# Moving VectorE's eviction of transposed probabilities from chunk 3 to chunk 1 in an attention loop

### What does this kernel compute?

```
q = _fq_sym(q, axis=-1)
k = _fq_sym(k, axis=-1)
v = _fq_sym(v, axis=2)
attn = jnp.einsum('bhqd,bhkd->bhqk', q, k)
attn = jax.nn.softmax(attn.astype(jnp.float32), axis=-1)
attn = _fq_unsigned(attn, axis=-1)
out = jnp.einsum('bhqk,bhkd->bhqd', attn, v)
```

### What does the change do?

The chunk that VectorE evicts becomes chunk 1 instead of chunk 3, and it does so in step 1 instead of step 6. The PSUM banks of chunks 2 and 3 are swapped. TensorE transposes chunks 0 and 1 in step 0, chunk 2 in step 2 and chunk 3 in step 4; the value products move to steps 3, 5, 6 and 7, so all of a slot's are done within that slot. The waits and the flags of the accumulation follow.

```diff
--- before.py
+++ after.py
@@ -683,7 +683,7 @@
     LN_TOP = float(np.log(255.0))
 
     ORDER = (2, 3, 6, 7, 4, 0, 1, 5)
-    BANK = (0, 1, 0, 1)
+    BANK = (0, 1, 1, 0)
     QUARTERS = ((1, 3), (2, 0))
     vmax = v_scale[:, 1, :]
     vs_turned, vs_step, vs_reduced = chip.sem("vs_turned"), chip.sem("vs_steps"), chip.sem("vs_reduced")
@@ -844,10 +844,10 @@
                 if k == 0:
                     pe.wait_ge(exp_done, EXP0 + 2 * g + 2)
                     pe.wait_ge(out_s, OUT0 + 3 * g)
-                elif k == 1 and g:
-                    pe.wait_ge(out_v, g)
-                elif k > 1:
-                    pe.wait_ge(out_s, OUT0 + 3 * g + k - 1)
+                elif k == 2:
+                    pe.wait_ge(out_v, g + 1)
+                elif k == 3:
+                    pe.wait_ge(out_s, OUT0 + 3 * g + 1)
                 for b in range(GB):
                     at = k * SC + b * P
                     last = nc.tensor.transpose(turn[BANK[k]][:, b, :], prob[n % 2][1][:, at:at + P].bitcast(F16),
@@ -855,13 +855,13 @@
                 last.then_inc(turned, 1)
 
             def sums(g, n, k):
-                if k == 3:
+                if k == 1:
                     pe.wait_ge(out_v, g + 1)
                 else:
-                    pe.wait_ge(out_s, OUT0 + 3 * g + k + 1)
+                    pe.wait_ge(out_s, OUT0 + 3 * g + (1, None, 2, 3)[k])
                 for b in range(GB):
                     last = nc.tensor.matmul(outp[n // T][:, n % T, :], probt[k][:, b, :], v_int[n // T][:, EC // P + k * GB + b, :],
-                                            start=False, stop=(k == 3 and b == GB - 1))
+                                            start=False, stop=False)
                 last.then_inc(summed, 1)
 
             def dma_sums(i, g, n, half):
@@ -873,7 +873,7 @@
                     pe.wait_ge(dma_turned[n % 2], DMA0 + 16 * (i * (SLOTS // 2) + n // 2 + 1))
                 for b in range(half * 2 * GB, (half + 1) * 2 * GB):
                     last = nc.tensor.matmul(outp[n // T][:, n % T, :], probt_dma[n % 2][:, b, :], v_int[n // T][:, b, :],
-                                            start=(b == 0), stop=False)
+                                            start=(b == 0), stop=(b == 4 * GB - 1))
                 if half == 1:
                     last.then_inc(dma_summed, 1)
 
@@ -890,21 +890,20 @@
                 g = i * SLOTS + n - 1
                 if c == 0:
                     turns(g, m, 0)
-                    if g:
-                        sums(g - 1, (m - 1) % SLOTS, 3)
-                elif c == 1:
                     turns(g, m, 1)
                 elif c == 2:
+                    turns(g, m, 2)
+                elif c == 3:
                     dma_sums(ii, g, m, 0)
                 elif c == 4:
-                    turns(g, m, 2)
+                    turns(g, m, 3)
                 elif c == 5:
-                    turns(g, m, 3)
-                elif c == 6:
                     sums(g, m, 0)
                     sums(g, m, 1)
+                elif c == 6:
+                    sums(g, m, 2)
+                    sums(g, m, 3)
                 elif c == 7:
-                    sums(g, m, 2)
                     dma_sums(ii, g, m, 1)
 
             def body(i, first, last):
@@ -936,7 +935,6 @@
                 body(i, i == 0, i == PAIRS - 1)
             for c in range(CH):
                 finish_slot(PAIRS, 0, c)
-            sums(HEADS * T - 1, SLOTS - 1, 3)
 
         @block.vector
         def _(dve):
@@ -972,9 +970,9 @@
                                         ALU.mult, ALU.add).then_inc(bias_ready, 1)
 
             def turned_out(g):
-                dve.wait_ge(turned, TURNED0 + 4 * g + 4)
-                dve.wait_ge(summed, SUMMED0 + 4 * (g - 1) + 4)
-                nc.vector.tensor_copy(probt[3][:].bitcast(U16), turn[BANK[3]][:].bitcast(U16)).then_inc(out_v, 1)
+                dve.wait_ge(turned, TURNED0 + 4 * g + 2)
+                dve.wait_ge(summed, SUMMED0 + 4 * (g - 1) + 2)
+                nc.vector.tensor_copy(probt[1][:].bitcast(U16), turn[BANK[1]][:].bitcast(U16)).then_inc(out_v, 1)
 
             def total_sum(head, j):
                 dve.wait_ge(exp_done, EXP0 + 2 * T * (head + 1))
@@ -986,7 +984,7 @@
 
             def output(head, j):
                 dve.wait_ge(inv_step, INV0 + 2 * head + 2)
-                dve.wait_ge(summed, SUMMED0 + 4 * T * (head + 1))
+                dve.wait_ge(dma_summed, DSUM0 + T * (head + 1))
                 dve.wait_ge(o_moved, MOVED0 + head + 1 - 2)
                 nc.vector.tensor_tensor(o_pair[j][:], outp[j], inv[j][:].unsqueeze(2).to_broadcast((P, T, HD)),
                                         ALU.mult).then_inc(o_taken, 1)
@@ -999,7 +997,7 @@
                         if not (last and ahead >= SLOTS):
                             copy(i, ahead, pos)
 
-                        if c == 6 and not (first and n == 0):
+                        if c == 1 and not (first and n == 0):
                             turned_out(i * SLOTS + n - 1)
                         done = None if n % T > 1 or first and n < 2 else 2 * i - 1 + n // T
                         j = (n // T + 1) % 2
@@ -1007,7 +1005,7 @@
                             total_sum(done, j)
                         if done is not None and n % T == 0 and c == 6:
                             inverse(done, j)
-                        if done is not None and n % T == 1 and c == 2:
+                        if done is not None and n % T == 1 and c == 0:
                             output(done, j)
                         if c == 5 and not (last and ahead >= SLOTS):
                             find_max(i * SLOTS + ahead, ahead)
@@ -1068,12 +1066,12 @@
                     g = i * SLOTS + n
                     exps(i, g, n, 0)
                     if not (first and n == 0):
-                        for k in range(3):
+                        for k in (0, 2, 3):
                             turned_out(g - 1, k)
                     exps(i, g, n, 1)
 
             each_pair(act, body)
-            for k in range(3):
+            for k in (0, 2, 3):
                 turned_out(HEADS * T - 1, k)
             act.wait_ge(out_s, OUT0 + 3 * HEADS * T)
     chip.loads += 1
```

### Where does the old version spend its time?

How to read it: one execution, slowest core, us unless ns; L and a number is a source line. 1 busy time by engine, 2 the same in 40 slices (tenths; PEclk the granted TensorE clock), 3 DMA queues, 4 the chain that set the end, 5 groups by cost and what they waited for, 6 DMA issues and landing times. The chain is left out here.

```text
span 2835.4 us, 42128 instructions
## 1 busy us (share of the span) xinstructions
PE 2608.0 (92%) x16680; PEld 1324.6 (47%) x16680; DVE 1825.1 (64%) x2736; ACT 1040.8 (37%) x929; POOL 555.3 (20%) x206
## 2 busy tenths in 40 slices
PE   6999999999999999999977888888877999899998
PEld 3444444444444444444434544544453448544443
DVE  5855555555555555555488999999974434666673
ACT  3111111111111111111268999999992215311100
POOL 0500000000000000000045654655631280100100
PEclk9999999999999999999989999999998995899999
DMA  6244433443443344344368888888875214000000
GB/s 245 51 106 103 118 95 90 118 111 77 108 124 94 85 118 110 82 111 114 74 184 196 189 197 210 192 194 213 190 147 197 89 60 77 1 16 1 15 4 30
DMA packets 557197, 321.52 MB, mean 113 GB/s; under 512 B 401952, under 2 KB 533280, under 8 KB 552352
## 3 DMA queue, kind: packets, MB, share of 16 engines
q1 hardware_dynamic: 557088, 319.91, 44.7%
HBM read 149.95 MB, written 69.21 MB: 77 GB/s over the span
## 5 line engine op out<-in xcount | busy, mean ns | idle before, releaser
L502 PE MATMUL kv_acc<-kv_whi,kv_xthi 128*128 128x512 f16 x2048 | 776.9, 379 | 5.3 <-DVE kv_xtlo L558 5.3
L502 PE MATMUL kv_acc<-kv_wlo,kv_xthi 128*128 128x512 f16 x2048 | 776.7, 379 | 0.0
L502 PE MATMUL kv_acc<-kv_whi,kv_xtlo 128*128 128x512 f16 x2048 | 776.7, 379 | 0.0
L959 DVE TENSOR_SCALAR_CACHE_REDUCE at_sc<-at_score 128x1024 f32<-128x1024 f32 x512 | 601.4, 1219 | 22.6 <-PE at_score L838 14.8
L1057 ACT ACTIVATE at_sc<-at_sc,at_bias,at_qs 128x4096 uint16<-128x4096 f32 x128 | 484.9, 3792 | 0.8 <-DVE at_bias L971 0.8
L545 ACT ACTIVATE kv_parts<-kv_key 128x1024 f16<-128x1024 f32 x64 | 67.6, 1057 | 860.2 <-DVE kv_key L583 860.2
L502 PEld LDWEIGHTS kv_acc<-kv_whi,kv_xthi 128*128 128x128 f16 x2048 | 200.5, 98 | 247.4 <-DVE kv_xtlo L558 5.8
L502 PEld LDWEIGHTS kv_acc<-kv_whi,kv_xtlo 128*128 128x128 f16 x2048 | 200.5, 98 | 242.1 <-issue 0.8
L502 PEld LDWEIGHTS kv_acc<-kv_wlo,kv_xthi 128*128 128x128 f16 x2048 | 200.5, 98 | 241.6 <-issue 0.6
L564 DVE SCALAR_TENSOR_TENSOR kv_key<-kv_acc,kv_bias 128x512 f32<-128x512 f32 x128 | 88.5, 691 | 336.4 <-PE kv_acc L502 336.4
L783 POOL MEMSET at_magic<- 128x1 f32 x1 | 0.1, 99 | 1290.4 <-POOLq L405 1290.4
(11 more groups left out here) (203 smaller groups left out, 3133.9 us busy)
## 6 DMA issues: line engine op xcount, KB each, us to landing
kv_rows<-in_ctx SPq DMA_DIRECT2D x64, 512.0 KB, 7.8
keys_turned<-kv_kt SPq DMA_DIRECT2D x32, 1024.0 KB, 5.2
values<-kv_val SPq DMA_DIRECT2D x32, 1024.0 KB, 9.7
at_v_raw<-values SPq DMA_DIRECT2D x16, 2048.0 KB, 8.4
at_kt<-keys_turned SPq DMA_DIRECT2D x32, 512.0 KB, 5.1
x<-keys_turned SPq DMA_DIRECT2D x31, 512.0 KB, 5.2
wq_stage<-in_wkv SPq DMA_DIRECT2D x4, 2048.0 KB, 7.7
x<-in_x SPq DMA_DIRECT2D x2, 2048.0 KB, 8.7
```

What stands on the lines that cost most here:

```text
L502: last = nc.tensor.matmul(acc[c][:], a[s][:, k, :], b[:, c, k, :], start=(k == 0 and q == 0), stop=(k == KD - 1 and q == 2))
L959: nc.vector.tensor_scalar(sc[n % 2][:, c * SC:(c + 1) * SC], score[pos % 2][:], 1.0, None, ALU.mult, ALU.max, accum_out=part_max[n % 2][:, ...
```

### What were the times without the change?

| | us |
|---|---|
| median of 3 runs (lowest to highest) | 2834.98 (2834.07 to 2837.23) |
| the profiled execution: time, span | 2837.23, 2835.4 |
| busy over the span: PE, DVE, ACT | 2608.0, 1825.1, 1040.8 |
| in the stretch 1570 to 2030 us (460 us, inside the cross attention): PE, DVE, ACT, POOL busy | 374.20, 451.98, 451.89, 265.88 |
| 1600 to 2000 us: exponentials (2 a slot), count and mean of one | 76, 3.790 |
| 1600 to 2000 us: score copies by VectorE, idle before them in total | 4.6 |
| 1600 to 2000 us: ScalarE's evictions, idle before them in total | 7.2 |

### Did it help?

The edit cost 0.52% of the run time.

The kernel took 2849.85 us after the change (2848.94 to 2850.80), against 2834.98 us before: a ratio of 1.0052, 95% interval 1.0041 to 1.0063. It became slower by 14.9 us. The two profiled executions took 2837.23 and 2849.09 us, with spans of 2835.4 and 2847.3 us, so the traces hold 11.9 us of it.

A forecast was written before the change was run, and what follows sets the result against it. A loop of waits through four engines' queues was to set the attention slot at 10.90 us instead of 10.53; over 64 slots 24 us, 2835 + 24 = 2859 us. Predicted 2858 us, between 2840 and 2872.

The forecast's parts named there:

- which wait closes the loop: Attention stage: no instruction removed; moving VectorE's eviction from chunk 3 to chunk 1 changes the waits; ScalarE idles about 0.55 us a slot.
- The new loop: Waits through four engines' queues, from the second exponential's end through the next one, after the change: 10.90 us a slot.
- The old loop: The same accounting of waits in the kernel before: 9.86 us, hidden below the slot's 10.53 us.
- (10.90 - 10.53) x 64: Loss over 64 attention slots, each going from 10.53 to 10.90 us: 24 us, making 2835 into 2859 us.
- VectorE's wait of 0.12 us: VectorE waits about 0.12 us a slot for the fourth transposes, now one step earlier; saving 8 us at most.
- The prediction's way to the other side: More overlap keeps the loop under 10.4 us, VectorE loses its 0.12 us wait: 2829 us; faster by over 0.2%: 0.10.

### Why the direction was right and the size too large

**The main cause.** The change made the kernel 14.9 us slower (2834.98 to 2849.85). It puts VectorE's eviction behind the score copy of step 1 and puts the transposes of the next chunk behind that eviction. This closes a ring from ScalarE's second exponential through TensorE's transposes and score product, VectorE's copy and eviction, TensorE's chunks 2 and 3 and ScalarE's third eviction to the next second exponential. The ring is 10.80 us long, more than the 10.59 us that a slot took before; over 48 slots in the middle of the stage the mean slot is now 10.81 us. With the eviction alone moved ahead of that copy the kernel took 2826.75 us instead of 2849.85 and the mean slot fell from 10.81 to 10.42 us: the 14.9 us come from the eviction's place in VectorE's queue, not from its chunk, its bank or its engine.

**"The change removes no instruction, it changes which wait closes the loop": right.** Exponentials and score copies kept their lengths (3790 ns, 1221 against 1219 ns). ScalarE's idle time ahead of its evictions went from 7.2 us for 38 slots to 14.8 us for 37, which is 0.40 us a slot where 0.55 was forecast.

**"The new loop is 10.90 us": nearly right.** The trace has 10.80. Of the 0.10 us too much, 0.07 is one term: the transposes were put 0.22 us behind the end of the second exponential, and start 0.15 us behind it. The 0.22 came from a row of before in which the transposes stood behind a score product that started late:

```profile
1807.03 0.60 PE L838 MATMUL at_score<-x,at_q 128*128 128x512 f16 x2 [0.38 <-DVE at_sc L959]
1807.47 0.61 PE L853 MATMUL at_turn<-ident,at_sc 128*128 128x128 f16 x8
```

Score products are followed 0.44 us later by what stands behind them, so here the product and not the exponential set the start. The rest is 0.01 to 0.02 us in several steps. That the steps add up one to one was shown by putting 16 more products of 0.47 us into the ring: the slots at the full TensorE clock went from 10.80 to 11.27 us. That the ring passes through the two sets of transposes ahead of the score product was shown by taking one set (0.45 us) from that place: the slots of the first pair of heads went from 10.81 to 10.38 us, and the kernel took 2837.45 us, 12.4 of the 14.9 us less.

**"The old loop was 9.86 us and hidden (shorter than the busy time of a slot)": right as far as tested.** The same 0.47 us of products put ahead of the third chunk's transposes in the old kernel left it at 2837.23 us (ratio 1.0008, 0.9998 to 1.0018). Its length was not measured; its slack is at least those 0.47 us.

**"(10.90 - 10.53) x 64 is 24 us": mis-sized at both ends.** The measured difference is 14.9 us. The loss of a slot was forecast as 0.37 us and is 0.22: 0.09 of the 0.15 too much lies in the new slot (10.90 against 10.81), 0.06 in the old one (10.53 against 10.59). The slot of before was put at 10.53 us by dividing 400 us by the 38 slots counted in it, and a stretch that cuts slots at both ends can't give the mean to better than a fraction of a slot. The starts of the second exponentials give 10.59 us: slots of 10.49 to 10.57 us, and every fourth of 10.83 with a head's output, so the slot with the output was 0.33 us longer than its neighbours. After the change it is 0.03 us longer (10.83 against 10.80): the ring hides the rest. 0.22 us for 64 slots is 14 us.

**And not every slot counts alike.** In the two profiled executions (2837.23 and 2849.09 us, 11.9 us apart) the first five slots, which hold two waits for quantised values, became 2.5 us shorter (69.96 to 67.49 us). The first such slot fell from 21.13 to 18.96 us, the second from 17.42 to 16.09. In the first one, the DMA sums that wait for those values stand ahead of two sets of transposes before, and ahead of one after: from the first of these sums to the next second exponential it is 4.55 us before (1453.82 to 1458.37) and 3.70 after (1453.17 to 1456.87). That this order is the whole reason is not shown; the second wait was not read in this way. The 48 slots in the middle lost 10.4 us and the other ten 3.4. Together that is 11.3 of the 11.9 us. The prediction had no term for the first slots. The medians lie 3 us further apart than these two executions, mostly because the profiled one of before is the slowest of its kernel's five.

**"The change may save VectorE's wait of 0.12 us for the fourth set of transposes, 8 us at most": right in kind, too small, and outweighed.** Before, one score copy of each slot starts late; in the code it waits for the fourth set of transposes, the second row here:

```profile
1802.71 1.22 DVE L959 TENSOR_SCALAR_CACHE_REDUCE at_sc<-at_score 128x1024 f32<-128x1024 f32 x1
...
1803.29 0.61 PE L853 MATMUL at_turn<-ident,at_sc 128*128 128x128 f16 x8
...
1804.05 1.23 DVE L959 TENSOR_SCALAR_CACHE_REDUCE at_sc<-at_score 128x1024 f32<-128x1024 f32 x1
```

Start to start the two copies are 1.34 us apart instead of 1.15. So the wait costs 0.19 us a slot, more than the 0.12 us of idle between the records, because records of one engine overlap. In the kernel with the eviction one step earlier VectorE's idle time ahead of its score copies is 0.7 us in 400 us, where it was 4.6 before; most slots take 10.29 to 10.32 us, where they took 10.49 to 10.57, and that kernel is 8 us faster than the one before the change. The prediction's way to the other side (the loop stays under 10.4 us, VectorE loses its wait, 2829 us) is what that kernel shows, within 3 us.

The Trainium skill, in Perfetto Trace Analysis, section "Per-instruction lifecycle: what the profiler-reported window actually captures", says that the spreading of a semaphore update falls outside the window that the profiler shows. The trace agrees: in the kernel after the change VectorE's eviction is shown to 1815.41 us (1814.72 + 0.69), and the transposes that wait for it start at 1815.46, a step of 0.05 us that the prediction put at 0.06.

### What carries over to other kernels?

Where two engines are over 95% busy, add up the ring of waits that one period closes, with the places in each engine's queue, and compare it with the busy time: here a ring of 10.8 us, 0.2 us longer than the slot before, cost 0.5%, though VectorE and ScalarE both still looked over 96% busy. A small eviction that another engine's queue waits for should stand ahead of the long copies, not behind them: here one copy's difference in place was worth 23 us. Take the period from the starts of one repeated instruction over many periods, not from a count in a fixed stretch, and price a wait by the starts of the instructions around it, as the idle time between their records showed 0.12 us of 0.19.

### What did the hardware show that was not expected?

One kernel had 16 more products in the ring, between the transposes of chunk 2 and those of chunk 3, and took 2898.77 us. In the slots read, its TensorE stood idle twice in a row, 1.08 us for a score copy and 0.65 us for the exponential, and later 1.1 to 1.5 us for VectorE's eviction. Apart from the first slots, which wait for values, its granted clock was lower in 18 slots, with a mean of 0.86 over the slot; in the one read in detail it fell right after the first two of these waits. The rows below are of neighbouring slots of that kernel; the same 16 transposes took 1.07 us in one and 1.83 us in the next:

```profile
1637.77 0.60 PE L838 MATMUL at_score<-x,at_q 128*128 128x512 f16 x2 [1.08 <-DVE at_sc L956]
1639.03 1.07 PE L853 MATMUL at_turn<-ident,at_sc 128*128 128x128 f16 x16 [0.65 <-ACT at_sc L1054]
...
1642.48 0.62 PE L853 MATMUL at_turn<-ident,at_sc 128*128 128x128 f16 x8 [1.47 <-DVE at_probt L974]
...
1649.06 0.61 PE L838 MATMUL at_score<-x,at_q 128*128 128x512 f16 x2 [1.08 <-DVE at_sc L956]
1650.32 1.83 PE L853 MATMUL at_turn<-ident,at_sc 128*128 128x128 f16 x16 [0.65 <-ACT at_sc L1054]
1651.94 1.91 PE L838 MATMUL at_score<-x,at_q 128*128 128x512 f16 x4
```

In the 3.5 us around those slow transposes the granted clock is 0.52, near the lower level of 1.2 GHz:

```profile
1650.30:1653.80 3.50, 3.48 (x20) 2.08 (x20) 2.00 (x3) 3.50 (x1) 0.00 (x0) 0.52 0.90 370
```

Such a slot takes 12.09 to 12.51 us instead of 11.27; these products lie in the ring. That both kinds of slot begin with the same idle times is not explained by these runs: what decides which slots are slow stays open. The Trainium skill, in TensorE: Matmul & The Clock Gate, section "Part 1: The HAM clock gate", states that the throttled clock is the default and that activity releases it. The trace agrees as far as, between 1570 and 2100 us, the lower clock was seen in the kernel whose TensorE idles most (73% busy from 1600 to 2000 us, against 76% after the change) and not in the kernels before and after. In those two the granted clock is 1.00 in every stretch read between 1570 and 2100 us, so it has no part in what the slots of that stretch lost.
